# Two of eight key tiles of the probabilities transposed by DMA instead of TensorE

**Trace summary.** The page is one execution under the profiler, slowest core; times in us unless marked ns, Lnnn a source line. Parts: engine busy times, 40 slices in busy tenths (PEclk is TensorE's granted clock), DMA queues, the critical chain, the costliest instruction groups (busy, mean ns, idle before and its releaser), DMA issues.

```text
span 547.3 us, 8040 instructions; the slowest of 8 cores (542.8 to 547.3 us)
## 1 busy us (share of the span) xinstructions
PE 523.0 (96%) x2848; PEld 407.1 (74%) x2848; DVE 396.8 (73%) x665; ACT 387.8 (71%) x683; POOL 303.8 (56%) x277
## 2 busy tenths in 40 slices
PE   0899999999999999999989999999999999999997
PEld 0678777777777777777668877777777777777775
DVE  3744877878888888888392378888877887778853
ACT  2355888888888888877223688888888888888730
POOL 1732656566666666645363154656666666655421
PEclk9999999999999999999999999999999999999999
DMA  7116323233333333300000733233333222222004
GB/s 223 38 39 173 78 58 78 61 81 86 87 80 83 84 87 82 81 3 1 0 2 0 196 74 78 61 74 76 80 78 78 58 59 59 58 59 58 1 3 152
DMA packets 22088, 38.44 MB, mean 70 GB/s; under 512 B 3488, under 2 KB 3616, under 8 KB 22048
## 3 DMA queue, kind: packets, MB, share of 16 engines
q1 hardware_dynamic: 22048, 37.92, 28.5%
HBM read 10.65 MB, written 2.10 MB: 23 GB/s over the span
## 4 chain that ended last, share of the span: by engine, by line
PE 71%; DVE 17%; ACT 6%; issue 3%; DMA 1%; POOL 1%; SPq 0%; POOLq 0%; ACTq 0%
PE ps_t L818 16%; PE ps_s L801 14%; PE ps_qk L738 11%; PE ps_pv L836 9%; DVE neg_max L614 6%; DVE probs_t_low L626 6%; PE ps_s L881 5%; PE ps_pv L842 5%; PE ps_s L777 4%; PE ps_s L749 4%; ACT probs L454 3%; DVE head_out L639 2%; ACT probs_t L465 2%; DMA raw<-weights 1%; PE ps_t L777 1%
## 5 line engine op out<-in xcount | busy, mean ns | idle before, releaser
L350 POOL TENSOR_SCALAR probs<-probs,row_inv 128x1024 f32<-128x1024 f32 x128 | 144.4, 1128 | 149.3 <-DVE row_inv L620 142.1
L454 ACT ACTIVATE probs<-ps_s,neg_max 128x1024 f32<-128x1024 f32 x128 | 143.6, 1122 | 50.0 <-DVE neg_max L614 49.0
L626 DVE TENSOR_TENSOR probs_t_low<-ps_t,probs_t 128x512 f16<-128x512 f32 x256 | 164.0, 682 | 15.2 <-ACT probs_t L465 13.8
L465 ACT ACTIVATE probs_t<-ps_t 128x512 fp32r<-128x512 f32 x256 | 139.1, 596 | 26.8 <-PE ps_t L818 26.8
L614 DVE TENSOR_REDUCE neg_max<-ps_s 128x1 f32<-128x1024 f32 x128 | 154.3, 1206 | 0.0
L801 PE MATMUL ps_s<-k_lh,q_parts 128*128 128x512 f32 x512 | 149.3, 413 | 0.0
L818 PEld LDWEIGHTS ps_t<-cst,probs 128*128 128x128 f32 x1024 | 113.6, 140 | 41.5 <-issue 20.2
L818 PE MATMUL ps_t<-cst,probs 128*128 128x128 f32 x1024 | 138.8, 277 | 3.1 <-DVE probs_t_low L626 2.3
L801 PEld LDWEIGHTS ps_s<-k_lh,q_parts 128*128 128x128 f32 x512 | 86.9, 189 | 11.5 <-ACT probs L454 0.6
L738 PE MATMUL ps_qk<-xn,wqk 128*128 128x512 f32 x336 | 94.9, 392 | 0.0
L738 PEld LDWEIGHTS ps_qk<-xn,wqk 128*128 128x128 f32 x336 | 62.9, 188 | 15.0 <-ACT qk_full L429 0.8
(11 more groups left out here) (58 smaller groups left out, 404.2 us busy)
## 6 DMA issues: line engine op xcount, KB each, us to landing
raw<-weights SPq DMA_DIRECT2D x32, 256.0 KB, 2.7
k_lh<-qk_part SPq DMA_DIRECT2D x64, 128.0 KB, 2.3
q_parts<-qk_part SPq DMA_DIRECT2D x32, 256.0 KB, 3.1
q_parts<-qk_part SPq DMA_DIRECT2D x64, 128.0 KB, 3.1
xin<-x SPq DMA_DIRECT2D x8, 256.0 KB, 8.9
out<-xin SPq DMA_DIRECT2D x8, 256.0 KB, 2.4
cst<-consts SPq DMA_DIRECT2D x1, 128.0 KB, 3.9
par<-small SPq DMA_DIRECT2D x1, 28.0 KB, 4.5
```

The lines of the kernel that those rows point to most:

```text
L350: nc.gpsimd.tensor_scalar(probs[:, s, :], probs[:, s, :], row_inv[:, g % 4:g % 4 + 1], PROB_SCALE, ALU.mult, ALU.mult).then_inc(s_norm, 1)
L454: nc.scalar.activation(probs[:, g % LAG, :].rearrange("p (b n) -> p b n", b=2), ps_s[:, b:b + 2, :], ACT.Exp, bias=neg_max[:, g % 4:g % 4 ...
L465: nc.scalar.activation(probs_t[:, 4 * b:4 * b + 4, q:q + P], ps_t[:, b, :].rearrange("p (k q) -> p k q", k=4), ACT.Copy).then_inc(s_phigh, 1)
L626: nc.vector.tensor_tensor(probs_t_low[:, 4 * b:4 * b + 4, q:q + P], ps_t[:, b, :].rearrange("p (k q) -> p k q", k=4), probs_t[:, 4 * b:4 * ...
```

**Timings so far.**

| what | value |
|---|---|
| time, median of 3 runs | 547.43 us (547.11 to 548.31) |
| profiled execution's span, slowest core | 547.3 us (cores 542.8 to 547.3) |
| PE busy | 523.0 us (96%) |
| DVE busy | 396.8 us (73%) |
| ACT busy | 387.8 us (71%) |
| POOL busy | 303.8 us (56%) |
| chain that ended last | PE 71%, DVE 17%, ACT 6%, issue 3%, DMA 1%, POOL 1% |
| L842, short matmuls of the low parts | x256, 33.7 us busy |
| `k_lh` and `q_parts` copies of 128 KB | x64 each, landing in a median 2.3 and 3.1 us |

**Reference program.**

```python
xn = group_norm(x, groups=32) * w + b              # x: [8, 512, 1024]
q, k, v = (conv1x1(xn, w_, b_) for ...)             # 8 heads of 64 channels
attn = softmax(einsum('bhcn,bhcm->bhnm', q, k) * 64 ** -0.5, axis=-1)   # 1024 x 1024 a head
out = einsum('bhnm,bhcm->bhcn', attn, v)
x = x + conv1x1(out, wp, bp)
```

**Patch.** Key tiles 0 and 1 of each query tile take another way. After the scaling, GpSimd writes their 256 columns as f16 (`pair` part 0) and then the rest of the subtraction, also f16 (part 1); one transposing DMA on SyncE's queue turns both parts into `pair_t`. TensorE transposes only tiles 2 to 7 (`KP` = 6, three a PSUM bank), and the copies of the high and low parts shrink with them. V of these two tiles is kept as three bf16 parts: ScalarE writes the first, VectorE the rest after it, ScalarE the second, GpSimd the third. `probs_v` gets two matmuls with the first two parts and four short ones in place of two. In the loop, the transposing DMA of tile `g` stands on SyncE's queue ahead of the Q and K copies.

```diff
+KD = 2
+KP = QT - KD
+KB = KP // 2
+CD = P * KD
...
+        pair = sb("pair", [P, LAG, 2, CD], F16)
+        pair_t = sb("pair_t", [P, 2, 2 * KD, HALF], F16)
+        v_two = sb("v_two", [P, HEADS, KD, P], BF16)
+        v_third = sb("v_third", [P, HEADS, KD, CH], BF16)
...
+            def flip_pair(n, g):
+                sp.wait_ge(s_ptwo, G * n + g + 1)
+                k, q = g // 4, P * (g % 4)
+                if NG * n + k >= 2:
+                    sp.wait_ge(s_pv, NG * n + k - 1)
+                sp.dma_start_transpose(pair_t[:, k % 2, :, q:q + P],
+                                       pair[:, g % LAG, :, :].rearrange("p w n -> p (w n)")).then_inc(s_pair[g % 4], 16)
             for n in range(N):
                 put_qk(n, 0, 0)
                 for i in range(RAW):
                     next_unit(n, i)
                 put_qk(n, 0, 1)
                 next_unit(n, RAW)
-                for i in range(2, 2 * HEADS):
-                    put_qk(n, i // 2, i % 2)
-                    if 4 * i - 4 in SPLIT_AT:
-                        after = SPLIT_AT[4 * i - 4] + RAW
-                        if n < N - 1 or after < FIRST_NEXT:
-                            next_unit(n, after)
+                for g in range(G):
+                    flip_pair(n, g)
+                    i = g // 4 + 2
+                    if g % 4 == 1 and i < 2 * HEADS:
+                        put_qk(n, i // 2, i % 2)
+                        if 4 * i - 4 in SPLIT_AT:
+                            after = SPLIT_AT[4 * i - 4] + RAW
+                            if n < N - 1 or after < FIRST_NEXT:
+                                next_unit(n, after)
...
+                def split_pair(g):
+                    s, before = g % LAG, G * n + g - LAG
+                    pool.wait_ge(s_norm, G * n + g + 1)
+                    if before >= 0:
+                        pool.wait_ge(s_pair[before % 4], 16 * (before // 4 + 1))
+                    nc.gpsimd.tensor_scalar(pair[:, s, 0, :], probs[:, s, 0:CD], 1.0, None, ALU.mult).then_inc(s_pone, 1)
+                    pool.wait_ge(s_pone, G * n + g + 1)
+                    nc.gpsimd.tensor_tensor(pair[:, s, 1, :], probs[:, s, 0:CD], pair[:, s, 0, :],
+                                            ALU.subtract).then_inc(s_ptwo, 1)
+                def v_last(t):
+                    pool.wait_ge(s_vtwo, KD * n + t + 1)
+                    nc.gpsimd.tensor_tensor(v_third[:, :, t, :], v_rest[:, t, :].rearrange("p (h c) -> p h c", h=HEADS),
+                                            v_two[:, :, t, CH:P], ALU.subtract).then_inc(s_vthird, 1)
...
                 qk_low(0)
+                v_last(0)
+                v_last(1)
                 qk_low(1)
                 weight_low(n, 0)
                 for g in range(G + LAG):
...
                         qk_low(qk_piece(g - 1)[0])
                     if 1 <= g <= G:
                         normalise(g - 1)
+                        split_pair(g - 1)
                     if g in SPLIT_OUT_AT:
-                        split_out(SPLIT_OUT_AT[g], s_norm, G * n + g)
+                        split_out(SPLIT_OUT_AT[g], s_ptwo, G * n + g)
                     if g in SPLIT_AT and (n < N - 1 or SPLIT_AT[g] < FIRST_NEXT):
                         weight_low(n, SPLIT_AT[g])
-                split_out(NG - 1, s_norm, G * n + G)
+                split_out(NG - 1, s_ptwo, G * n + G)
...
+                def v_one(t):
+                    act.wait_ge(s_v, QT * n + t + 1)
+                    nc.scalar.activation(v_two[:, :, t, 0:CH], v_bank(t).rearrange("p (h c) -> p h c", h=HEADS),
+                                         ACT.Copy).then_inc(s_vone, 1)
+                def v_next(t):
+                    act.wait_ge(s_vrest, KD * n + t + 1)
+                    nc.scalar.activation(v_two[:, :, t, CH:P], v_rest[:, t, :].rearrange("p (h c) -> p h c", h=HEADS),
+                                         ACT.Copy).then_inc(s_vtwo, 1)
...
                 def exp(g):
                     b = 2 * (g % 2)
+                    if g == 0:
+                        act.wait_ge(s_vthird, KD * (n + 1))
+                    if g >= LAG:
+                        act.wait_ge(s_ptwo, G * n + g - LAG + 1)
...
                     q = P * (g % 4)
-                    nc.scalar.activation(probs_t[:, 4 * b:4 * b + 4, q:q + P],
-                                         ps_t[:, b, :].rearrange("p (k q) -> p k q", k=4), ACT.Copy).then_inc(s_phigh, 1)
+                    nc.scalar.activation(probs_t[:, KB * b:KB * b + KB, q:q + P],
+                                         ps_t[:, b, 0:P * KB].rearrange("p (k q) -> p k q", k=KB),
+                                         ACT.Copy).then_inc(s_phigh, 1)
...
                 qk_out(0)
                 qk_high(0)
-                v_high(0)
+                v_one(0)
                 qk_out(1)
-                for t in (1, 2, 3):
-                    v_high(t)
+                v_one(1)
+                v_next(0)
+                v_high(2)
+                v_next(1)
+                v_high(3)
...
+                def v_minus_one(t):
+                    dve.wait_ge(s_vone, KD * n + t + 1)
+                    if t == 0:
+                        dve.wait_ge(s_xlow, parts_done(n, CT - 1))
+                    nc.vector.tensor_tensor(v_rest[:, t, :].rearrange("p (h c) -> p h c", h=HEADS),
+                                            v_bank(t).rearrange("p (h c) -> p h c", h=HEADS), v_two[:, :, t, 0:CH],
+                                            ALU.subtract).then_inc(s_vrest, 1)
...
-                        for k in range(4):
-                            c = 4 * b + k
+                        for k in range(KB):
+                            c = KD + KB * b + k
                             last = nc.tensor.transpose(ps_t[:, b, P * k:P * k + P], probs[:, g % LAG, P * c:P * c + P],
                                                        ident)
...
                     for b in range(2):
                         pe.wait_ge(s_phigh, 2 * G * n + 8 * k + 7 + b)
-                        for kt in range(4 * b, 4 * b + 4):
+                        for kt in range(KB * b, KB * b + KB):
                             nc.tensor.matmul(ps_pv[:, :], v_view[:, h, kt, :], probs_t[:, kt, :], start=kt == 0, stop=False)
+                    for j in range(4):
+                        pe.wait_ge(s_pair[j], 16 * (NG * n + k + 1))
+                    for kt in range(KD):
+                        nc.tensor.matmul(ps_pv[:, :], v_two[:, h, kt, :], pair_t[:, k % 2, kt, :], start=False, stop=False)
                     pe.wait_ge(s_plow, 2 * G * n + 8 * k + 8)
-                    for kt in range(QT):
+                    for kt in range(KP):
                         r = slice(CH * (kt % 2), CH * (kt % 2) + CH)
-                        last = nc.tensor.matmul(ps_pv[r, :], v_short[:, h, kt, :], probs_t_low[:, kt, :], start=False,
-                                                stop=kt >= QT - 2)
+                        nc.tensor.matmul(ps_pv[r, :], v_short[:, h, kt, :], probs_t_low[:, kt, :], start=False, stop=False)
+                    for kt in range(KD):
+                        nc.tensor.matmul(ps_pv[0:CH, :], v_third[:, h, kt, :], pair_t[:, k % 2, kt, :], start=False,
+                                         stop=kt == KD - 1)
+                        last = nc.tensor.matmul(ps_pv[CH:P, :], v_two[:, h, kt, 0:CH], pair_t[:, k % 2, KD + kt, :],
+                                                start=False, stop=kt == KD - 1)
                     last.then_inc(s_pv, 1)
                 early, last = 3 * (CT - 1), 3 * CT
```

More of the change, by code:

```diff
@@ L90, in attention_blocks @@
         xn = sb("xn", [P, 2, CT, T], F32R)
-        va = sb("va", [P, CT + 1, 2 * T], F32R)
+        va = sb("va", [P, 3584 + HEADS * KP * P], F32R)
         qk_full = sb("qk_full", [P, HALF])
@@ L101, in attention_blocks @@
         x_norm = probs
-        probs_t = sb("probs_t", [P, QT, HALF], F32R)
-        probs_t_low = sb("probs_t_low", [P, QT, HALF], F16)
-        v_short = sb("v_short", [P, HEADS, QT, CH], BF16)
+        probs_t = sb("probs_t", [P, KP, HALF], F32R)
+        probs_t_low = sb("probs_t_low", [P, KP, HALF], F16)
+        v_short = sb("v_short", [P, HEADS, KP, CH], BF16)
+        pair = sb("pair", [P, LAG, 2, CD], F16)
+        pair_t = sb("pair_t", [P, 2, 2 * KD, HALF], F16)
+        v_two = sb("v_two", [P, HEADS, KD, P], BF16)
+        v_third = sb("v_third", [P, HEADS, KD, CH], BF16)
         head_out = sb("head_out", [P, HALF])
@@ L130, in attention_blocks @@
         ps_qk = ctx.enter_context(nc.psum_tensor("ps_qk", [P, HALF], F32))
-        v_view = va[:, 1:CT + 1, :].rearrange("p r (h t c) -> p (r h) t c", h=2, t=QT)
-        a_view = va[:, 0:CT, :].rearrange("p r (w t) -> p r w t", w=2)
+        v_view = va[:, 3584:3584 + HEADS * KP * P].rearrange("p (h t c) -> p h t c", h=HEADS, t=KP)
+        a_view = va[:, 0:8 * T].rearrange("p (r w t) -> p r w t", r=CT, w=2)
```

(41 more changed lines are left out.)

**Predicted.** GpSimd, at 3.31 us a tile, was to replace TensorE as the limit, cancelling TensorE's 26 us saving; 4 us for the tiles and 15 us for SyncE's stalls at head changes were added, giving 566 us, range 532 to 594.

**Outcome.** The edit cost 21.7% of the run time.

The changed kernel takes 667.08 us (median; before on the same chip: 547.43, from 547.1 to 548.3), ratio 1.217 (1.215 to 1.219): slower by 119.7 us. The forecast was 566 us, range 532 to 594. The profiled execution has a span of 665.4 us. In some executions, whatever the kernel, the cores of one die show a lower granted clock than the others and the time is 2 to 12% longer; all times here are of the other executions.

A forecast was written before the change was run, and what follows sets the result against it.

The forecast's parts named there:

- GpSimd takes over as the limit: Loop over query tiles: GpSimd, at 3.31 us a tile, exceeds TensorE's new 3.08 us, so TensorE's 26 us gain is lost.
- GpSimd's time for a tile: Loop over query tiles: 2.08 us of old work plus 1.23 us for copy, subtraction and hand-offs gives 3.31 us.
- level with the old period: Loop over query tiles: GpSimd's forecast 3.31 us a tile about equals the 3.28 us a tile took before.
- the sum: Whole kernel: predicted loss of 4 us for the tiles and 15 us for the head changes, giving 566 us.
- The gaps: GpSimd, each query tile: two hand-offs between dependent operations were to add about 0.2 us.
- The stall at head changes: SyncE's queue, 14 head changes: late K copies overrun the slack by 1 to 2 us each, partly hidden; 15 us summed.
- The slack: Head change before: K copies start at 121.63 us, take 1.10, next scores start at 125.08; 2.35 us counted as spare.
- The price of a transposing DMA: SyncE's queue: no measured row existed; a plain 128 KB DMA, landing in 2.3 us, was cited instead.
- TensorE's saving: TensorE, each query tile: 0.27 us fewer transposes, 0.07 us more matmuls; 0.20 us less, 26 us over 128 tiles.
- The way to the other side: GpSimd's 16-bit forms run at twice the priced speed, TensorE stays the limit, about 530 us; no separate chance given.

**Why the prediction was wrong.**

The change took two of eight key tiles off TensorE's transposes, gave GpSimd a 16-bit copy and a subtraction for each query tile, and sent the result through a transposing DMA on SyncE's queue. The forecast was 566 us; 667.1 us was measured, against 547.4 before.

**The main cause** is GpSimd's added work. With copy and subtraction left out and the DMAs kept, the kernel took 581.8 us; with both left out 534.9 us, where before took 550.9; with only the DMAs left out 630.0 us. So the work on GpSimd alone costs 98 us and the DMAs alone 47 us; both together cost 135.7, as they partly overlap, and TensorE's side gives 16 back: +119.7.

**That GpSimd takes over as the limit** was forecast, and holds: the chain that ended last passes through it for 67%, and without the DMAs it is busy 92% of the loop.

**The step that failed is GpSimd's time for a tile**, forecast at 3.31 us and so "level with the old period", worth 4 us in the sum. In its place the kernel with the whole change but the DMAs was 81.9 us slower than before: GpSimd had 3.63 us of busy time and 0.33 us between operations, 3.96 us a tile, against an old period of 3.28. The subtraction was priced well (0.66 us, measured 0.675). The copy was priced at 0.37 us and took 0.851, an estimated 62 us over 128 tiles. The price came from the scaling, which has two operations, and the copy has one. The gaps were priced at 0.2 us, for two new hand-offs only, but GpSimd, with no time to spare, also paid those between its old operations: an estimated 17 us more. The 4 us of the sum with these two and 2 us for the subtraction come to 85, near the 81.9.

**The copy's form is not the whole of it.** Written as two multiplications it took 0.404 us, close to its forecast price, and the kernel 629.3 us: that gave 38 us back, and the time was still above the range, which ended at 594. What is left there are the waits below, with a GpSimd that needs an estimated 3.51 us a tile. No run has the cheaper copy without the DMAs.

**The stall at head changes**, where the K copies stand on SyncE's queue behind a tile's scaling, copy, subtraction and transposing DMA, was the right mechanism, sized too small: 1 to 2 us each, partly hidden, 15 us in the sum. The trace has 13 waits of 3.5 us, 45.4 us. The slack was read wrongly: 2.35 us were counted from the end of the copies' row on the queue, 1.10 us after its start. That row shows the issue of the copies, not their landing, and scores that wait for them start 3.04 us after its start. Of the 3.45 us before, only 0.4 were slack, and the copies now start 4.18 us after their data are ready, where it was 0.03.

**What the forecast left out** is the wait of the probabilities' product for `pair_t`, 33.0 us. SyncE's queue takes its entries in order, and a weight load on it waits for a subtraction that GpSimd makes only behind the work of the next two query tiles; the transposing DMAs behind it wait too. With the weight load moved behind two more of them this wait fell to 5.9 us. The two waits trade with each other: with the K copies ahead of the transposing DMA the scores' wait fell to 4.3 us, that for `pair_t` rose to 63.1 us, and the kernel took 673.0 us. So they can't be added to GpSimd's work as separate losses. What is shown is what goes when all the DMAs go: 37 us with GpSimd's new work in place (667.1 to 630.0), 47 us without it. How much of that is the order of the queue and how much the transposing DMAs themselves is not shown.

**The price of a transposing DMA** had no row, and a plain one of 128 KB, landing in 2.3 us, stood in for it; it lands in 2.5. The Trainium skill, *Advanced Engine Details and Errata*, section "X-Bar Transpose (TRN2)", says that transposing DMAs are as fast as regular ones. The landing agrees with that; the time in SyncE's queue does not: 1.2 us each, where a plain copy of 128 KB has 0.59 us.

**TensorE's saving** of 26 us was too high: 16 us with all costs of the new way left out. The transposes lost 28 us of busy time where 35 were counted on (0.27 us a tile), but TensorE as a whole 13.3.

**The way to the other side**, that 16-bit forms run at twice the speed priced, did not occur: the subtraction with 16-bit result and one 16-bit operand kept the price of the 32-bit one (675 ns for 256 elements, 1278 for 512), and the copy took 404 ns at best where 370 were priced. The Trainium skill, *GPSIMD Engine Reference*, section "Elementwise — side-by-side cycle accounting", puts an operation with two inputs on a floor of about 2.6 cycles an element set by the read port. At the 1.2 GHz of that section this is an estimated 2.2 ns. The trace is near it: between the two sizes here lie 603 ns for 256 elements, 2.4 ns each.

**What to carry to other kernels.**

Work moved to an idle engine is free only up to that engine's own load: sum its work for one period, with the gap between every pair of its operations, and price each new operation from a row of the very same form, operand count and type, or measure it alone first. A share of 56% over the whole kernel left 1.2 us a tile here, and 1.5 us were added. When results go round through a queue that takes entries in order, list what each entry waits for: an entry that waits for a late engine holds back every later one, and moving it only changes who waits.

**What the runs showed of the hardware.**

- Scores that wait for two plain copies of 128 KB on SyncE's queue started 3.04 us after the start of the copies' row in the changed kernel, though that row is 1.22 us long.
- The same GpSimd copy of 128x256 f32 to f16 took 851 ns as a `tensor_scalar` with one multiplication and no second operation, and 404 ns with two multiplications; all 128 of each lie within 3% (849 to 860, 403 to 408). Why is open: the one form was not tried with a 32-bit result.
- A transposing DMA between buffers of the core, 128x512 f16 (128 KB), held SyncE's queue for 1.19 us (minimum; plain copy of 128 KB 0.59 us in the median) and landed in 2.4 to 4.6 us, median 2.5. 128 of them raised the packets under 512 B from 3488 to 73120.
- TensorE's granted clock was 1.00 in the loop before, where it was busy 188.55 of 190 us, and 0.93 after, with 172.37 of 220 us and idle stretches of up to 5.1 us. Its two levels are 1.2 and 2.4 GHz, so the mean says that a part of the loop ran at the lower one. The four score matmuls that followed 4.26 us of idle time (at 435.41 us of the trace after) took 1.82 us, and 1.17 us where TensorE had been busy just before (at 428.64 us); single transposes take 277 ns in the mean before and 292 ns after.
